# A router folded into the down projection, ranking one step nearer, and scores of heads 2 and 3 before 0 and 1

## The diff under test

- A table row of the second table gets 8 more columns, `pe @ wr_centred`, and the down projection 8 more columns, `w_down @ wr_centred`, where `wr_centred` is the router with its column mean taken off. Both are made in the kernel's first stage. So `h1` comes with the router product in columns 128 to 136, and the logits are that product times the row's reciprocal deviation, plus the bias. `turn_xn`, `keep_xn` and `route` go away.
- Four blocks of 136 columns don't fit one PSUM bank; the fourth goes to another bank, and the residual is added in two VectorE instructions.
- Finding the experts, counting and placing are done for step n-2, not n-3. In the list of ScalarE `scale_xn` goes behind `exp_rows`.
- The scores go in the order of heads 2, 3, 0, 1, 6, 7, 4, 5, and those of 2 and 3 are issued ahead of the value and gate projection.
- The parts of the schedule and what is left of routing after the last step are moved; moving the slots begins at tile 16, not 24.

```diff
-    PO = D + INNER
+    DE = D + NE
+    PO = DE + INNER
...
-        PEELED = 24
+        PEELED = 16
+        HEADS = (2, 3, 0, 1, 6, 7, 4, 5)
...
             # TensorE, slot
                 turn_k(st)
+                score(st, 0, ((2, 3),))
                 if not is_last(st):
                     project_vg(nx, range(G))
-                score(st, 0)
+                score(st, 0, ((0, 1),))
                 if pv.exists:
                     project_down(pv, False)
-                if ppp.exists:
-                    rank(ppp)
+                if pp.exists:
+                    rank(pp)
...
-                score(st, 1)
+                score(st, 1, ((2, 3), (0, 1)))
...
                 attend(st, 2)
-                if pp.exists:
-                    turn_xn(pp, None if is_last(st) else nx)
-                attend(st, 3, lambda: route(pp) if pp.exists else None)
+                attend(st, 3)
...
             # TensorE, first stage
+            for k in range(KT):
+                last = T.transpose(bank[6][:, k * P:(k + 1) * P], wd[:, k, 0:D], ident[:, :])
+            last.then_inc(down_T, 1)
+            pe_.wait_ge(down_T_kept, 1)
+            for k in range(KT):
+                last = T.matmul(bank[5][:, k * NE:(k + 1) * NE], wd_T[:, k, :], wr_centred[:, :], start=True, stop=True)
+            last.then_inc(down_router, 1)
...
             # VectorE
-                V.tensor_tensor(h1_sb[st.g][:, :, :], PJ[0][:, :].rearrange("p (b d) -> p b d", b=G), po_rows[st.g][:, :, 0:D], ALU.add).then_inc(h1_summed, 1)
+                V.tensor_tensor(h1_sb[st.g][:, 0:G - 1, :], PJ[0][:, 0:(G - 1) * DE].rearrange("p (b d) -> p b d", b=G - 1), po_rows[st.g][:, 0:G - 1, 0:DE], ALU.add)
+                V.tensor_tensor(h1_sb[st.g][:, G - 1, :], OX[1][:, 0:DE], po_rows[st.g][:, G - 1, 0:DE], ALU.add).then_inc(h1_summed, 1)
...
             def keep_logits(st):
-                wait(dve, logits_out, 1, st, 1)
-                V.tensor_tensor(logits[:, :, :], PJ[1][:, 0:G * NE].rearrange("p (b e) -> p b e", b=G), brb[:, :].unsqueeze(1).broadcast_to([P, G, NE]), ALU.add).then_inc(top_steps, 1)
+                wait(dve, ln_scaled, 1, st, 1)
+                V.tensor_tensor(logits[:, :, :], h1_sb[st.g][:, :, D:DE], ln_rstd[:, :].unsqueeze(2).broadcast_to([P, G, NE]), ALU.mult).then_inc(logits_scaled, 1)
+                wait(dve, logits_scaled, 1, st, 1)
+                V.tensor_tensor(logits[:, :, :], logits[:, :, :], brb[:, :].unsqueeze(1).broadcast_to([P, G, NE]), ALU.add).then_inc(top_steps, 1)
...
                     bias_gates(nx, (0, 1))
-                if ppp.exists:
-                    find_top(ppp)
+                if pp.exists:
+                    keep_logits(pp)
+                    find_top(pp)
...
-                def between():
-                    if pp.exists:
-                        keep_logits(pp)
-                    parts(st)
-                sum_heads(st, 3, between)
+                sum_heads(st, 3)
                 normalise(st)
...
             # ScalarE, slot
                 exp_weights(st, range(MID, LATE))
-                if pp.exists:
-                    scale_xn(pp)
                 if not is_last(st):
                     log_gates(nx)
-                if ppp.exists:
-                    exp_top(ppp)
+                if pp.exists:
+                    exp_top(pp)
                 exp_weights(st, range(LATE, NH))
                 if not is_last(st):
                     exp_rows(nx)
                 if pp.exists:
-                    keep_xn(pp)
+                    scale_xn(pp)
```

More of the change, by code:

```diff
@@ L148, in build @@
         wr = sb("wr", [P, NE])
+        wr_centred = sb("wr_centred", [P, NE])
+        wd_T = sb("wd_T", [P, KT, P])
         brb = sb("brb", [P, NE])
@@ L168, in build @@
         ident = sb("ident", [P, P])
-        h1_sb = [sb(f"h1_sb{g}", [P, G, D]) for g in range(2)]
+        h1_sb = [sb(f"h1_sb{g}", [P, G, DE]) for g in range(2)]
         ln_stats = sb("ln_stats", [P, G, 6])
@@ L240, in build @@
             wvg = mix("wvg", [P, KT, INNER + 2 * NH])
-            wd = mix("wd", [P, KT, D])
+            wd = mix("wd", [P, KT, DE])
             taps = mix("taps", [P, KT, TAPS])
@@ L293, in build @@
         weights_in = sem("weights_in")
+        router_in = sem("router_in")
+        ones_ready = sem("ones_ready")
+        router_summed = sem("router_summed")
+        router_centred = sem("router_centred")
+        down_T = sem("down_T")
+        down_T_kept = sem("down_T_kept")
+        down_router = sem("down_router")
+        down_router_kept = sem("down_router_kept")
+        trouter_kept = sem("trouter_kept")
         pe_in = sem("pe_in")
@@ L396, in build @@
         xn_ready = sem("xn_ready")
-        xn_T = sem("xn_T")
-        xn_T_kept = sem("xn_T_kept")
-        logits_out = sem("logits_out")
+        logits_scaled = sem("logits_scaled")
         top_steps = sem("top_steps")
@@ L413, in build @@
         LAST = Step(NC - 1, 1)
-        WEIGHTS_IN = 16 * (7 + 2 * KT + 2 * G + 2)
+        WEIGHTS_IN = 16 * (6 + 2 * KT + 2 * G + 1)
         def steps(slot, engine):
@@ L456, in _ @@
             sp.dma_start(wup[:, :], w_up).then_inc(wup_in, 16)
+            sp.dma_start(wr[:, :], w_r).then_inc(router_in, 16)
+            sp.dma_start(wd[:, :, 0:D], w_down.rearrange("(k p) n -> p k n", p=P)).then_inc(router_in, 16)
             sp.dma_start(ids_i[:, :], x.rearrange("b (c t) -> (b c) t", t=L)).then_inc(ids_in, 16)
-            for dst, src in ((wq, w_q), (wk, w_k), (wd, w_down)):
+            for dst, src in ((wq, w_q), (wk, w_k)):
                 sp.dma_start(dst[:, :, :], src.rearrange("(k p) n -> p k n", p=P)).then_inc(weights_in, 16)
@@ L475, in _ @@
             sp.wait_ge(tpe_kept, 1)
+            sp.wait_ge(trouter_kept, 1)
             sp.dma_start(table_po.rearrange("(t p) n -> p t n", p=VR), tpo_sb[:, :, :]).then_inc(table_po_out, 16)
@@ L604, in _ @@
                 if t == 0:
+                    pe_.wait_ge(router_in, 32)
+                    pe_.wait_ge(ones_ready, 1)
+                    T.matmul(bank[5][:, 0:NE], ones_pp[:, :], wr[:, :], start=True, stop=True).then_inc(router_summed, 1)
                     pe_.wait_ge(wup_in, 16)
+                    pe_.wait_ge(router_centred, 1)
                     continue
@@ L624, in turn_x @@
                         wait(pe_, row_steps, 5, st.prev, 1)
-                        if st.prev.exists and st.prev.prev.exists and st.prev.prev.prev.exists:
-                            wait(pe_, top_steps, 4, st.prev.prev.prev.prev, 1)
                     for b in range(G):
@@ L640, in project_qk @@
                         wait(pe_, cols_kept, 1, st, 1)
-                        if st.prev.exists and st.prev.prev.exists:
-                            wait(pe_, xn_T_kept, 1, st.prev.prev.prev, 1)
                     for k in range(KT):
@@ L659, in turn_og @@
                     for b in range(G):
-                        last = T.transpose(SC[k][:, b * L:(b + 1) * L], po_rows[st.g][:, b, D + k * P:D + (k + 1) * P], ident[:, :])
+                        last = T.transpose(SC[k][:, b * L:(b + 1) * L], po_rows[st.g][:, b, DE + k * P:DE + (k + 1) * P], ident[:, :])
                     last.then_inc(og_T, 1)
@@ L692, in project_down @@
                     wait(pe_, k_tm_kept, 2, st.next, 1)
+                    if st.n < NSTEP - 2:
+                        wait(pe_, gates_biased, G, st.next.next, G)
+                        wait(pe_, v_kept, G, st.next.next, G)
                 else:
@@ L695, in project_down, with score @@
                 for b in range(G):
+                    to = PJ[0][:, b * DE:(b + 1) * DE] if b < G - 1 else OX[1][:, 0:DE]
                     for k in range(KT):
-                        last = T.matmul(PJ[0][:, b * D:(b + 1) * D], y[:, k, b * L:(b + 1) * L], wd[:, k, :], start=k == 0, stop=k == KT - 1)
+                        last = T.matmul(to, y[:, k, b * L:(b + 1) * L], wd[:, k, :], start=k == 0, stop=k == KT - 1)
                 last.then_inc(down_proj, 1)
-            def score(st, k, pairs=((0, 1), (2, 3))):
+            def score(st, k, pairs):
                 if k == 0:
                     wait(pe_, q_kept, KT, st, KT)
-                    wait(pe_, y_ready, KT, st.prev, KT)
                 for pair in pairs:
+                    if k == 0 and pair == (0, 1):
+                        wait(pe_, y_ready, KT, st.prev, KT)
                     if k:
-                        wait(pe_, sd_ready, NH, st, pair[1] + 1)
+                        wait(pe_, sd_ready, NH, st, HEADS.index(pair[1]) + 1)
                     for b in range(G):
@@ L717, in turn_gates @@
                 wait(pe_, k_tm_kept, 2, st.prev, 2)
-                ranked = st.prev.prev.prev if st.prev.exists and st.prev.prev.exists else st.prev
-                if ranked.exists:
-                    wait(pe_, place_steps, 4, ranked.prev, 1)
+                if st.prev.exists and st.prev.prev.exists:
```

(144 more changed lines are left out.)

27 lines of the change are left out of this document (5 added, 22 removed).

## The computation

```python
h = pe[x]                                        # 8 sequences of 2048 tokens, 128 wide
h = h + mlstm(layernorm(h))                      # inner width 256, 8 heads of 32, short conv, gates
xf = layernorm(h)
logits = xf @ Wr.T + br                          # 8 experts
probs = softmax(logits); top2_prob, top2_idx = top_k(probs, 2)
hid = gelu(xf @ W1[e] + b1[e]); o = hid @ W2[e] + b2[e]
h = h + sum over the two experts of top2_prob * o
```

## The kernel as it stood

| of the profiled execution | |
|---|---|
| its own time | 1758.59 us |
| its span | 1756.7 us |
| TensorE busy, matmul | 1464.5 us (83%) |
| VectorE busy | 1336.9 us (76%) |
| ScalarE busy | 856.1 us (49%) |
| GpSimd busy | 927.1 us (53%) |
| stretch 700 to 900 us: TensorE, VectorE busy | 177.50 us, 170.52 us of 200.00 |
| the same stretch: ScalarE, GpSimd busy | 112.31 us, 109.80 us of 200.00 |
| granted TensorE clock in that stretch | 0.96 of full speed |
| stretch 1400 to 1600 us (experts): TensorE busy | 196.52 us of 200.00 |

### One profiled run, no edit

How to read it: one execution, slowest core, us unless ns; L and a number is a source line. 1 busy time by engine, 2 the same in 40 slices (tenths; PEclk the granted TensorE clock), 3 DMA queues, 4 the chain that set the end, 5 groups by cost and what they waited for, 6 DMA issues and landing times. The chain is left out here.

```text
span 1756.7 us, 34371 instructions
## 1 busy us (share of the span) xinstructions
PE 1464.5 (83%) x10695; PEld 1223.4 (70%) x10695; DVE 1336.9 (76%) x4332; ACT 856.1 (49%) x2191; POOL 927.1 (53%) x883
## 2 busy tenths in 40 slices
PE   3489899999898899988888998988888899999800
PEld 1267787777776777777666777777777799999700
DVE  5268888888888888888888888888875667777622
ACT  1266655666655556665555565655533444444300
POOL 0243345655544555555444555554462237777776
PEclk8689999999999999999999999999989999999955
DMA  2432233223333323333343333333423457778742
GB/s 80 157 118 92 91 127 116 102 103 113 118 115 121 129 97 103 108 118 108 112 124 120 104 102 103 114 118 122 144 61 106 148 173 236 238 235 242 210 117 82
DMA packets 155800, 225.14 MB, mean 128 GB/s; under 512 B 24255, under 2 KB 132837, under 8 KB 151525
## 3 DMA queue, kind: packets, MB, share of 16 engines
q1 hardware_dynamic: 101669, 125.90, 21.2%
q0 software_dynamic: 30912, 76.07, 15.0%
q10 hardware_dynamic: 23040, 20.98, 3.6%
HBM read 160.29 MB, written 62.58 MB: 127 GB/s over the span
## 5 line engine op out<-in xcount | busy, mean ns | idle before, releaser
L1626 POOL TENSOR_SCALAR_AFFINE_SELECT decay<-decay 128x2048 f32<-128x2048 f32 x64 | 126.9, 2001 | 463.0 <-DMA decay<-stab_dram 463.0
L1638 POOL DMA_INDIRECT slot_in<-xn,slot_i x256 | 268.5, 1049 | 121.9 <-issue 74.0
L1481 ACT ACTIVATE decay<-decay,cols 128x128 f32<-128x128 f32 x1024 | 308.6, 387 | 38.0 <-POOL decay L1626 38.0
L1670 POOL DMA_INDIRECT expert_rows<-slot_out,out_slots x256 | 244.7, 956 | 119.6 <-issue 76.8
L738 PE MATMUL bank<-v,decay 128*128 128x132 f32 x2048 | 288.8, 289 | 15.4 <-DVE decay L1018 15.4
L738 PEld LDWEIGHTS bank<-v,decay 128*128 128x128 f32 x2048 | 261.9, 199 | 20.9 <-DVE decay L1018 18.8
L1559 ACT ACTIVATE hidden<-bank,w_now 128x256 f32<-128x256 f32 x320 | 134.6, 471 | 193.3 <-PE bank L866 147.5
L1018 DVE TENSOR_TENSOR decay<-bank,decay 128x512 f32<-128x512 f32 x256 | 165.0, 685 | 52.3 <-ACT decay L1481 50.3
L866 PE MATMUL bank<-tile_xT,w_now 128*128 128x256 f32 x640 | 168.2, 386 | 6.2 <-DVE tile_xT L1310 5.4
L873 PE MATMUL bank<-w_all,hidden 128*128 x1280 | 170.9, 277 | 2.1 <-ACT hidden L1559 2.1
L1609 POOL DMA_INDIRECT x_rows<-table_x,ids_T x132 | 125.6, 951 | 71.4 <-issue 39.9
(11 more groups left out here) (178 smaller groups left out, 2676.0 us busy)
## 6 DMA issues: line engine op xcount, KB each, us to landing
decay<-stab_dram SPq DMA_DIRECT2D x32, 2048.0 KB, 7.2
tile_rows<-slot_in SPq DMA_DIRECT2D x160, 128.0 KB
slot_out<-tile_out ACTq DMA_DIRECT2D x160, 128.0 KB
h<-h_sb SPq DMA_DIRECT2D x32, 256.0 KB, 2.5
h_again<-h SPq DMA_DIRECT2D x32, 256.0 KB, 3.7
out<-out_rows SPq DMA_DIRECT2D x32, 256.0 KB
slot_in<-zero_rows SPq DMA_DIRECT2D x33, 128.0 KB, 2.7
slot_in<-xn,slot_i POOLq DMA_INDIRECT x256, 2.2
```

The source lines that it names most:

```text
L1481: last = A.activation(e, e, ACT.Exp, bias=cols[st.g][:, 0, b * NH + h:b * NH + h + 1])
L1638: Q.indirect_dma_start(out=slot_in[:, :], out_offset=bass.IndirectOffsetOnAxis(ap=slot_i[st.g][:, j:j + 1], axis=0), in_=xn[st.g][:, j % G ...
L1670: Q.indirect_dma_start(out=expert_rows[st.n % AHEAD][:, j, :], out_offset=None, in_=slot_out[0:rows, :], in_offset=bass.IndirectOffsetOnAx ...
```

## A guess before measuring

The prediction took VectorE's list to pace each 37.33 us step: about 2.5 us removed less 1.0 us given back, net 1.5 us, over some 30 steps 45 us. It expected 1713 us, between 1694 and 1740.

## Measured

Change in run time: -3.9%.

The changed kernel takes 1691.04 us, the median of four runs (1685.06 to 1693.53), against 1759.41 us before (four runs): a ratio of 0.9607, 95% interval 0.9579 to 0.9634. It is 68 us faster.

What follows compares the result with a forecast made beforehand.

Steps and rivals of the forecast that it cites:

- VectorE's list paces the step, and ScalarE's order makes it wait: In the 32 steps: VectorE's waits of 1.17 and 0.47 us for exponentials behind ScalarE's normalising of rows shrink to little.
- the 37.33 us of one plain step: Length of one step, gates to gates, from which the forecast priced some 30 full steps, 45 us in all.
- the end of the step gain 0.98 us: At the step's end: VectorE's 0.80 us wait for the last head sums and the logits' add of 0.18 us go.
- gave back 1.0 us: Per step: logits' two instructions about 0.4 us, second residual add about 0.15, values and gates about half a microsecond later.
- The net of a plain step: Per step on VectorE's list: about 2.5 us removed, 1.0 us given back, net 1.5 us.
- the first stage: Ahead of the steps: forecast to grow by about 2 us of router products.
- after the steps: Shorter routing after the last step: forecast to give back about the 2 us that the first stage grows.
- The way to a slower kernel that the forecast named: In the steps: the wait moves to GpSimd's mask, costing 0.5 us a step, about 1772 us; chance of slower 0.07.

## Review

### Why the prediction was wrong

The main cause of the gain is two moves in the engines' lists of instructions, not the folded router. One ended waits of VectorE and TensorE for ScalarE; the other took small VectorE instructions out from under GpSimd's mask of the decay (two instructions of 2.0 us in each step), whose end had held them up. Moving only the normalising of the rows behind the gate rows' exponentials on ScalarE, and only the parts of the schedule ahead of GpSimd's mask on VectorE, brings the kernel before to a ratio of 0.9675 (0.9639 to 0.9712), 57 of the 68 us.

- VectorE's list paces the step, and ScalarE's order makes it wait: right. With the normalising of the rows moved alone, VectorE's way from the weighting of the scores to the gate rows shrank from 8.3 to 7.0 us in a plain step (one without parts of the schedule), and the kernel took 0.9796 of the time before; undone in the changed kernel, this move cost 34 us.
- The forecast took the 37.33 us of one plain step for the length of all: this is the step of the sum that failed by most. The twelve steps around the schedule's parts had a mean of 40.0 us, up to 43.6, and they went to 36.6. The parts' move was in the diff and had no term in the sum. Moved alone, it gave a ratio of 0.9872 (0.9838 to 0.9905), or 22.5 us; put back in the changed kernel, the twelve steps were 40.0 us long again. The reason is seen in the trace before: these small instructions stood under GpSimd's mask, and one of eight elements a partition took up to 2.05 us, where it takes 0.22 us beside no mask. Their holds add up to 24.7 us; with the mask held back until the heads were normalised none of them took over 0.23 us, though the kernel took 1911.3 us then. TensorE, which waited for the head sum behind them, ran its next product slowly in four steps, over 5 us where it takes 3.65 in a plain step, at a granted clock of 0.58 of full speed in the longest.
- The forecast let the end of the step gain 0.98 us as the turned rows, the router product and the logits' add leave it. In plain steps the normalising of the heads behind the last head sum came 0.85 us sooner, and 1.0 us went back at once: it was held until the mask ended (2.6 us before, 3.6 us after, from its start to the convolution's). With the router still in place and both moves made, a plain step takes 36.0 us, against 36.2 with all of the change. So the folded router and the heads' order together are worth nothing in a plain step; over all 31 steps they are worth 6 us.
- The forecast gave back 1.0 us for the logits' two instructions, the second residual add and the later values; no stretch of VectorE's plain step in which these lie shows more than 0.1 us for them. The logits' product and add fell into gaps in which VectorE waited for the values, and the scores of heads 2 and 3 in part into TensorE's wait for the convolved input, so that the values came hardly later: TensorE's idle time ahead of the value projection is 8.6 us on the page after, against 21.1 before.
- The net of a plain step was thus 1.2 us, forecast 1.5: two errors of about 1 us nearly cancelled, which was luck. Over 31 steps it is 37 us; the twelve long steps give another 25 (a drop of 3.3 us each less the 1.2 of a plain step). The rest is small: some 3 us in the other steps, 1.1 us lost in the first stage, about 4 us won after the steps, where the forecast had about nothing.
- The way to a slower kernel that the forecast named, a wait that moves to the mask, did come, as a hold of VectorE and not only as a wait of ScalarE (58.4 us in all, 38.0 before): in plain steps it took back what the folded router had won, and no more.

### What to carry to other kernels

Price a periodic stage from all of its turns: list their lengths first, and ask what the long ones hold that the others don't. An instruction that is many times longer than its size allows is a wait in disguise, which no idle time in the page shows; look at what the other engines finish when it ends. And in this kernel small VectorE work between SBUF and SBUF was best placed where GpSimd's mask did not run.

### What the runs showed of the hardware

VectorE instructions with SBUF operands alone, most of them small, were held until a GpSimd mask instruction (128x2048, 2.0 us, SBUF to SBUF) ended. In the kernel before, the changed one and those with single moves, every first instruction of the normalising that took over 0.3 us, 21 to 28 of 32, ended 0.06 to 0.08 us after a mask instruction's end. Held back behind the normalising, the mask let all 32 run in 0.21 us. Instructions with one operand in PSUM were not held: the logits' add of 0.18 us and the head sums of 0.43 us ran beside the mask at their usual length. Nor was every instruction with SBUF operands alone held: a reciprocal of 32 elements a partition that began 0.1 us behind the start of a mask instruction took its usual 0.35 us, and sums and minima of one element and a constant took their usual 0.14 to 0.15 us there.

The Trainium skill states the hold in "SBUF — State Buffer", section "Who interferes with whom": a VectorE instruction with two SBUF inputs contends with a GpSimd instruction that reads SBUF, and the one that comes second is blocked for the whole of the first. The traces agree, with 1.79 us for a subtraction and 1.97 us for a product of two SBUF tensors that began within 0.3 us of the mask's start, 0.16 us beside no mask. The same section names `tensor_scalar` among the operations that can enter the modes that take the pair of ports; here one that reads an SBUF tensor and one value a partition took 2.05 us under the mask and 0.22 us beside none.
